# Splitting a gather semaphore, moving the clears, the row copies and the layer norm's centring in a two-layer graph kernel

### What does this kernel compute?

```python
def spline_conv(x, src, dst, pseudo, W, root, bias, n_nodes):
    b0 = _quad_basis(pseudo[:, 0])
    b1 = _quad_basis(pseudo[:, 1])
    B = (b0[:, :, None] * b1[:, None, :]).reshape(pseudo.shape[0], 9)
    x_src = x[src]
    msg = B[:, 0:1] * (x_src @ W[0])
    for k in range(1, 9):
        msg = msg + B[:, k:k + 1] * (x_src @ W[k])
    out = jax.ops.segment_sum(msg, dst, num_segments=n_nodes)
    return out + x @ root + bias

h = relu(spline_conv(x, src, dst, pseudo, W1, root1, b1, N))
h = relu(spline_conv(h, src, dst, pseudo, W2, root2, b2, N))
y = x + h
return (y - mean(y)) / sqrt(var(y) + 1e-5)      # over the 64 channels
```

### Which lines change?

- TensorE begins a layer's dense part when the last addition (`s_add`) is counted, instead of after a one-element memset (`mark`) that VectorE ran behind it.
- The gather semaphore is split by tile group, so `multiply` waits for a group's own gathers just before that group.
- In the middle GpSimd alone clears `acc`, both partition halves, by pairs of chunks; VectorE's clears are gone.
- In the middle VectorE copies the rows out of PSUM (before: ScalarE), and ScalarE makes the high part from the SBUF copy. Layer 1's first one-hot matmuls wait for the chunks that they read, a fifth at a time, instead of all.
- The layer norm's mean is no longer taken from the sum. `x_rows` is centred once on VectorE in the middle (`centre_x`), and the transposes back of layer 1 are matmuls by I - 1/64, so that the relu's rows arrive centred.
- Scaling by the reciprocal deviation is VectorE's (before: GpSimd's). The square root's table is loaded ahead of layer 1's activations; 1/64 goes into the square's scale.

```diff
@@ -324,9 +322,11 @@
                 table = (x, h_dram)[l]
                 if l == 1:
-                    for n, (c, m) in enumerate(CHUNKS):
-                        pool.wait_ge(s_dense, n // 2 + 1)
-                        nc.gpsimd.memset(acc[0:C, :, c * P:(c + m) * P], 0.0).then_inc(s_clear, 1)
+                    for p, ((c, m), (c2, m2)) in enumerate(DENSE_PAIRS):
+                        nodes = slice(c * P, (c2 + m2) * P)
+                        pool.wait_ge(s_dense, p + 1)
+                        nc.gpsimd.memset(acc[:, 0:KH - 1, nodes], 0.0)
+                        nc.gpsimd.memset(acc[0:C, KH - 1, nodes], 0.0).then_inc(s_clear, 1)
                     pool.wait_ge(s_hd, 16 * len(CHUNKS))
@@ -340,7 +340,7 @@
                             pool.indirect_dma_start(xg[:, b % 2, t, :], None, table,
                                                     bass.IndirectOffsetOnAxis(idx[:, b, t:t + 1], 0),
-                                                    ).then_inc(s_gather[b], 16)
+                                                    ).then_inc(s_gather[b][g], 16)
                 if l == 0:
@@ -367,14 +367,6 @@
                                                 ).then_inc(s_gx[l], 16)
-            for n, (c, m) in enumerate(CHUNKS):
-                y = h_rows[:, c:c + m, :]
-                pool.wait_ge(s_rstd, n + 1)
-                if n:
-                    pool.wait_ge(s_fin, n)
-                scale = yrstd[:, c:c + m].rearrange("p (j o) -> p j o", o=1).broadcast_to([P, m, C])
-                nc.gpsimd.tensor_tensor(y, y, scale, ALU.mult).then_inc(s_fin, 1)
-
         @block.scalar
         def _(act):
@@ -419,24 +410,29 @@
                 nc.scalar.activation(src_p[:, to, 0:n], src_b[:, to, 0:n], ACT.Identity, bias=lane[:]).then_inc(s_lane, 1)
-            def keep_rows(n):
+            def keep_high(n):
                 c, m = CHUNKS[n]
-                rows = ps_t[n % 4][0:P, 0:m * C].rearrange("p (j c) -> p j c", c=C)
-                act.wait_ge(s_ht, n + 1)
-                nc.scalar.copy(h_rows[:, c:c + m, :], rows).then_inc(s_hr, 1)
-                split_high(rows, c, m)
+                act.wait_ge(s_hr, n + 1)
+                split_high(h_rows[:, c:c + m, :], c, m)
+
+            def keep_middle(n):
+
+                c, m = CHUNKS[n]
+                split_middle(rest[:, n % 2, 0:m, :], c, m, n + 1)
             def square(n):
                 c, m = CHUNKS[n]
-                act.wait_ge(s_cent, n + 1)
-                nc.scalar.square(ysq[:, n % 2, 0:m, :], h_rows[:, c:c + m, :]).then_inc(s_sq, 1)
+                act.wait_ge(s_hr, len(CHUNKS) + n + 1)
+                if n >= 2:
+                    act.wait_ge(s_var, n - 1)
+                nc.scalar.activation(ysq[:, n % 2, 0:m, :], h_rows[:, c:c + m, :], ACT.Square,
+                                     scale=C ** -0.5).then_inc(s_sq, 1)
             def deviation(n):
                 c, m = CHUNKS[n]
                 act.wait_ge(s_var, n + 1)
-                nc.scalar.activation(ystd[:, c:c + m], yvar[:, c:c + m], ACT.Sqrt, bias=eps[:],
-                                     scale=1.0 / C).then_inc(s_std, 1)
+                nc.scalar.activation(ystd[:, c:c + m], yvar[:, c:c + m], ACT.Sqrt, bias=eps[:]).then_inc(s_std, 1)
             def keep_picked(body, b):
@@ -507,32 +503,31 @@
                                          ACT.Relu, bias=bias[l][half, :]).then_inc(s_relu, 1)
-                for n in range(len(CHUNKS) + 3):
-                    if n < len(CHUNKS) and n % 2 == 0:
+                if l == 1:
+                    nc.scalar.activation(ystd[:, 0:1], eps[:], ACT.Sqrt).then_inc(s_std, 1)
+                    act.wait_ge(s_std, 1)
+                for p in range(len(DENSE_PAIRS) + 1):
+                    pair = lambda back: range(2 * (p - back), 2 * (p - back) + 2) if 0 <= p - back < len(DENSE_PAIRS) else ()
+                    for n in pair(0):
                         activate(n)
-                        activate(n + 1)
-                    if l == 0:
-                        if 2 <= n < len(CHUNKS) + 2:
-                            keep_rows(n - 2)
-                        if n >= 3:
-                            c, m = CHUNKS[n - 3]
-                            split_middle(rest[:, (n - 3) % 2, 0:m, :], c, m, n - 2)
-                    else:
-                        if 2 <= n < len(CHUNKS) + 2:
-                            square(n - 2)
-                        if n >= 3:
-                            deviation(n - 3)
+                    for n in pair(1):
+                        (keep_high, square)[l](n)
+                        if n:
+                            (keep_middle, deviation)[l](n - 1)
+                (keep_middle, deviation)[l](len(CHUNKS) - 1)
         def turn_back(pe, l, n):
...
             pe.wait_ge(s_relu, l * len(CHUNKS) + n + 1)
             if n >= 4:
-                pe.wait_ge((s_hi, s_hr)[l], l * len(CHUNKS) + n - 4 + (2, 1)[l])
+                pe.wait_ge(s_hr, l * len(CHUNKS) + n - 4 + 1)
             for j in range(m):
-                last = nc.tensor.transpose(ps_t[n % 4][0:P, j * C:(j + 1) * C],
-                                           acc[C:2 * C, KH - 1, (c + j) * P:(c + j + 1) * P],
-                                           ident[C:2 * C, C:2 * C])
+                rows, nodes = ps_t[n % 4][0:P, j * C:(j + 1) * C], acc[C:2 * C, KH - 1, (c + j) * P:(c + j + 1) * P]
+                if l == 0:
+                    last = nc.tensor.transpose(rows, nodes, ident[C:2 * C, C:2 * C])
+                else:
+                    last = nc.tensor.matmul(rows, nodes, centre[C:2 * C, :], start=True, stop=True)
             last.then_inc(s_ht, 1)
@@ -573,10 +568,6 @@
             pe.wait_ge(s_ev, NBATCH)
             for l in range(2):
-                if l == 1:
-                    pe.wait_ge(s_hi, len(CHUNKS) + 1)
-                pe.wait_ge(s_parts, l * len(CHUNKS) + 1)
-
                 def pick_fifth(body, b, q):
@@ -593,9 +584,11 @@
                     body = i * Q + (l * BODIES + b)
-                    pe.wait_ge(s_gather[b], i * (16 * GATHERS[b]) + 16 * GATHERS[b] * (l * QUADS + 1))
-                    pe.wait_ge(s_picked, body + 2)
                     for g in range(G):
+                        each = 16 * DMA_TILES[b][g]
+                        pe.wait_ge(s_gather[b][g], i * each + each * (l * QUADS + 1))
+                        if g == G - 1:
+                            pe.wait_ge(s_picked, body + 2)
                         pe.wait_ge(s_rhs[g], body + 1)
                         for u in range(SIZES[g]):
@@ -618,7 +611,12 @@
                 for q in range(FIFTHS):
+                    ready = sum(c < (q + 1) * NQ for c, m in CHUNKS) if l else 0
+                    pe.wait_ge(s_parts, 1 + ready)
                     pick_fifth(l * BODIES, 0, q)
+                if l == 1:
+                    pe.wait_ge(s_hi, len(CHUNKS) + 1)
+                    pe.wait_ge(s_hr, len(CHUNKS))
                 pe.wait_ge(s_blank, l + 1)
                 if l == 0:
@@ -639,9 +637,12 @@
                                                         start=True, stop=True)
                             last.then_inc(s_gm[l], 1)
-                pe.wait_ge(s_acc, l + 1)
+                    pe.wait_ge(s_ga[l], T * WINDOWS)
+                pe.wait_ge(s_add, (l + 1) * T + 1)
                 if l == 0:
                     pe.wait_ge(s_w, 16 * 10)
+                else:
+                    pe.wait_ge(s_centre, 1)
                 for p, pair in enumerate(DENSE_PAIRS):
                     for k in range(KH):
@@ -785,19 +786,23 @@
                 link(nc.vector.tensor_copy(relT[:, T:T + BT], relT[:, 0:BT]))
-            LATE = 2
-
-            def clear(n):
-                c, m = CHUNKS[n]
-                dve.wait_ge(s_dense, n // 2 + 1)
-                nc.vector.memset(acc[C:2 * C, 0:KH - 1, c * P:(c + m) * P], 0.0).then_inc(s_clear, 1)
-
             def chunk_rest(n):
                 c, m = CHUNKS[n]
+                dve.wait_ge(s_ht, n + 1)
+                nc.vector.tensor_copy(h_rows[:, c:c + m, :], ps_t[n % 4][0:P, 0:m * C].rearrange(
+                    "p (j c) -> p j c", c=C)).then_inc(s_hr, 1)
                 if n >= 2:
                     dve.wait_ge(s_parts, n)
                 dve.wait_ge(s_hr, n + 1)
                 split_rest(h_rows[:, c:c + m, :], rest[:, n % 2, 0:m, :], c, m, n + 1)
+
+            def centre_x():
+
+                nc.vector.tensor_scalar(centre[C:2 * C, :], ident[C:2 * C, C:2 * C], -1.0 / C, None, ALU.add)
+                link(nc.vector.tensor_reduce(ysum[:], x_rows[:], AX, ALU.add))
+                link(nc.vector.tensor_scalar(ysum[:], ysum[:], -1.0 / C, None, ALU.mult))
+                mean = ysum[:].rearrange("p (j o) -> p j o", o=1).broadcast_to([P, NB, C])
+                nc.vector.tensor_tensor(x_rows[:], x_rows[:], mean, ALU.add).then_inc(s_centre, 1)
             def chunk_low(n):
@@ -900,7 +906,7 @@
                     dve.wait_ge(s_ev, NBATCH)
```

(86 more changed lines are left out.)

### What did one profiled run look like?

The page is one execution under the profiler, slowest core; times in us unless marked ns, Lnnn a source line. Parts: engine busy times, 40 slices in busy tenths (PEclk is TensorE's granted clock), DMA queues, the critical chain, the costliest instruction groups (busy, mean ns, idle before and its releaser), DMA issues.

```text
span 1481.6 us, 53101 instructions
## 1 busy us (share of the span) xinstructions
PE 1371.0 (93%) x19848; PEld 1319.1 (89%) x19848; DVE 1195.5 (81%) x5042; ACT 189.2 (13%) x420; POOL 1085.6 (73%) x1063
## 2 busy tenths in 40 slices
PE   3799999999999999999689999999999999999975
PEld 2799999999999999999469999999999999999962
DVE  7988887988898878888668888888798888888863
ACT  5300101111010101010130101101010101010002
POOL 8667777777777777777467777777777777777751
PEclk9999999999999999999799999999999999999987
DMA  4111111111211111111021111111111112111110
GB/s 104 25 37 37 39 38 39 37 40 38 42 39 38 39 38 39 37 39 39 14 46 40 38 39 38 39 41 38 37 40 39 39 38 39 37 39 39 34 23 22
DMA packets 59734, 57.04 MB, mean 38 GB/s; under 512 B 28612, under 2 KB 42612, under 8 KB 59483
## 3 DMA queue, kind: packets, MB, share of 16 engines
q0 software_dynamic: 33152, 34.01, 13.2%
q1 hardware_dynamic: 26428, 21.56, 4.9%
HBM read 53.70 MB, written 1.80 MB: 37 GB/s over the span
## 4 chain that ended last, share of the span: by engine, by line
PE 41%; POOL 25%; issue 16%; DVE 9%; DMA 5%; DVEq 1%; ACT 1%; POOLq 0%; SPq 0%
PE bank L586 32%; POOL xg L341 25%; PE bank L604 7%; DVE stage L711 3%; DMA xg<-h_dram,idx 3%; PE bank L648 2%; DVE acc L837 2%; DMA xg<-in_x_dram,idx 2%; DVEq L826 1%; DVE rhs L730 1%; DVE stage L678 1%; DVE basis L306 1%; DMA stage<-in_src_dram 0%; DVEq L837 0%; DVE hot L723 0%
## 5 line engine op out<-in xcount | busy, mean ns | idle before, releaser
L586 PE MATMUL bank<-parts,stage 125*128 125x192 bf16 x13300 | 1121.9, 246 | 19.8 <-DVE stage L711 12.8
L586 PEld LDWEIGHTS bank<-parts,stage 125*128 125x128 bf16 x13300 | 1093.7, 98 | 27.7 <-DVE stage L711 15.5
L711 DVE TENSOR_SCALAR stage<-src_p 125x640 bf16<-125x640 f16 (+1 forms) x2800 | 841.5, 327 | 7.0 <-PE bank L586 4.5
L341 POOL DMA_INDIRECT xg<-in_x_dram,idx x518 | 527.4, 1018 | 171.7 <-issue 163.1
L341 POOL DMA_INDIRECT xg<-h_dram,idx x518 | 519.2, 1002 | 165.2 <-issue 158.8
L837 DVE TENSOR_TENSOR acc<-acc,bank 128x40 f32 x1568 | 298.2, 190 | 218.0 <-PE bank L604 110.4
L604 PEld LDWEIGHTS bank<-rhs,xg 128*64 128x64 f32 x6272 | 196.7, 140 | 61.5 <-issue 46.0
L604 PE MATMUL bank<-rhs,xg 128*64 128x40 f32 (+1 forms) x6272 | 208.1, 228 | 42.0 <-DMA xg<-h_dram,idx 24.1
L445 ACT COPY xg<-bank 128x320 f32<-128x320 f32 x112 | 46.3, 413 | 1204.5 <-PE bank L586 1204.5
L730 DVE TENSOR_TENSOR rhs<-basis,hot 128x504 f32<-128x504 f32 x224 | 143.1, 680 | 14.8 <-DVE hot L723 0.2
L420 ACT ACTIVATE src_p<-src_b,lane 125x640 f16<-125x640 f16 x110 | 88.4, 804 | 2.8 <-issue 2.3
(11 more groups left out here) (74 smaller groups left out, 157.3 us busy)
## 6 DMA issues: line engine op xcount, KB each, us to landing
src_b<-src_dram SPq DMA_DIRECT2D x84, 156.2 KB
xg<-in_x_dram,idx POOLq DMA_INDIRECT x518
xg<-h_dram,idx POOLq DMA_INDIRECT x518
src_b<-src_dram SPq DMA_DIRECT2D x28, 125.0 KB
x_rows<-in_x_dram SPq DMA_DIRECT2D x1, 781.2 KB
stage<-in_edge_attr_dram SPq DMA_DIRECT2D x1, 768.0 KB
h_dram<-h_rows SPq DMA_DIRECT2D x4, 125.0 KB
out_dram<-h_rows SPq DMA_DIRECT2D x4, 125.0 KB
```

Source lines behind the costliest of these rows:

```text
L341: pool.indirect_dma_start(xg[:, b % 2, t, :], None, table, bass.IndirectOffsetOnAxis(idx[:, b, t:t + 1], 0),).then_inc(s_gather[b], 16)
L586: last = nc.tensor.matmul(ps_p[b % 2][:, r, 0:3 * C], pick[:, j, r * E:(r + 1) * E], parts[:, j].rearrange("p n c -> p (n c)"),  start=(j ...
L711: return nc.vector.tensor_scalar(pick[:, j, 0:n], src_p[:, b % 2, 0:n], float(P * j - MID), None, ALU.is_equal)
```

### How long did it take before?

| what | value |
|---|---|
| median of three | 1480.69 us (1480.32 to 1481.96) |
| the profiled execution's own time | 1483.38 us |
| its span in the trace | 1481.6 us |
| TensorE matmul busy | 1371.0 us (93%) |
| VectorE busy | 1195.5 us (81%) |
| GpSimd busy | 1085.6 us (73%) |
| ScalarE busy | 189.2 us (13%) |
| last gather of layer 0 issued | 720.58 us |
| dense part of the middle begins | 731.04 us |
| first gather of layer 1 issued | 759.69 us |
| last gather of layer 1 issued | 1435.46 us |
| dense part of the end begins | 1444.69 us |
| last GpSimd scaling ends | 1472.16 us |

### Faster or slower?

Faster: a run takes 0.66% less time than it did.

The kernel after took 1468.19 us (median of five, 1467.08 to 1472.49), the kernel before 1480.32 us beside it (1477.22 to 1481.96): a ratio of 0.9934, with a 95% interval of 0.9916 to 0.9952. By the medians that is 12.1 us less, where 7.5 had been forecast; the median lies 1.3 us under the stated range. The ratio makes it 9.8 us less, with an interval of 7.1 to 12.4, and the forecast's 7.5 lies inside it: by how much it was too small is not well known.

The account below looks back on a forecast made before the run. GpSimd's gathers were taken to set the pace inside a layer. First gather 5.5 us earlier, 2.6 saved behind the last gather, 0.5 lost at the end: -7.6 us, so 1473.2 us, range 1469.5 to 1477.0.

Parts of the forecast that it names:

- That GpSimd's gathers set the pace inside a layer, so only what moves the first gather or follows the last counts: Inside layers: layer 1 ends earlier only by its first gather's earlier start plus the tail's saving; earlier one-hot matmuls bring nothing.
- That the split saves 2.3 us behind each layer's last gather: Behind each layer's last gather: first group multiplied and added while the last three gathers run, about 2.3 us less each time.
- That releasing the dense part by the last addition saves 1.45 and 0.25 us: Start of the dense part: no wait for `mark` behind the last addition, 1.45 us less in the middle, 0.25 at the end.
- That the middle puts layer 1's first gather 5.5 us earlier in all: Middle: dense part about 3.8 us earlier; without VectorE's clears and with ScalarE relieved, last row copy and first gather 5.5 earlier.
- That the end, from the dense part to the last scaling, becomes 0.5 us longer: End, 27.5 us before: VectorE drops three operations per chunk, gains scaling; centring needs a second pass, table load leaves; 0.5 longer.
- The second pass of the centring: End, on TensorE: the centring matmuls need a second pass, put at some 2 to 3 us.
- That the sum can stop at the last scaling: Kernel's end: the sum counted the middle and the end up to the last scaling, with no term for the stretch behind.

### Why was the prediction right in direction and too small?

The main cause of the measured 12.1 us is the split of the gather semaphore. Put alone into the kernel before it brought 11.1 us (1468.97 us against 1480.07, ratio 0.9933), as much as the whole change (ratio 0.9934); taken out of the kernel after it left 1479.64 us against 1481.21 (ratio 0.9993), so the rest of the change together brings nothing that can be measured. The split works in two ways. The DRAIN of GpSimd, an instruction at the end of the program that the profile's rows leave out, became 6 us shorter (3.12 us instead of 9.16), and this DRAIN is what ended the kernel before; and TensorE starts earlier behind the last gather of each layer (2.5 and 2.4 us).

The two traces differ by 16.2 us: 2.3 up to layer 0's last gather, 3.9 from there to the dense part, 2.8 from there to layer 1's first gather, 1.9 given back between that gather and the last, 2.6 from there to the dense part, 2.0 in the end up to the last scaling, 4.5 behind it.

*That GpSimd's gathers set the pace inside a layer, so only what moves the first gather or follows the last counts.* This held for what bounds the loop: GpSimd runs its gathers with a 0.30 us gap through both layers in every trace. It did not hold that their rate would stay. In the three kernels in which TensorE may begin on a body's first group early, layer 0's last gather starts at 717.3 to 718.3 us; in the five without, at 719.9 to 721.2. The gaps are the same; the gathers themselves took 480.0 to 480.6 us against 482.3 to 483.8 over the same 480. In layer 1 no such pattern shows (480.4 to 482.5 against 479.3 to 484.8). Why gathers are shorter in layer 0 was not tried.

*That the split saves 2.3 us behind each layer's last gather.* This held: with it alone the two segments went from 10.5 to 8.0 and from 9.2 to 6.8 us.

*That releasing the dense part by the last addition saves 1.45 and 0.25 us.* This held: from the split alone to the kernel after, the same segments shrink by another 1.5 and 0.2 us.

*That the middle puts layer 1's first gather 5.5 us earlier in all.* It came 9.0 us earlier in the traces: 2.3 from layer 0's loop, 3.9 from the segment behind it (forecast 3.8), 2.8 from the dense part to the gather (forecast 1.7). Of these 2.8, 1.1 lie in the first dense rows, 10.48 us instead of 11.61, which belong to TensorE's clock and not to the rearrangement (granted clock 0.50 for the first 6.1 us of the dense part in before, for 3.8 in after; the end, below, shows the same); behind those rows the kernels without it took 17.05 us and those with it 15.4, so the rearrangement is worth the 1.7 that were forecast. But the step from an earlier gather to an earlier end failed here: this gather took 3.04 us instead of 0.95. VectorE makes twenty one-hot blocks in a row at that very moment, as its clears are gone and TensorE's earlier one-hot matmuls have freed the blocks' buffers; whether these blocks hold the gather up was not shown, as three gathers beside 25 such blocks in layer 0 took 0.95 us each. With the middle rearranged and nothing else the kernel took 1480.08 us against 1480.07: 1.7 us won ahead of the gather, 2.1 lost in it.

*That the end, from the dense part to the last scaling, becomes 0.5 us longer.* It became 2.0 us shorter, from 27.5 to 25.5. Of this, 1.1 lie in the first dense rows, 11.47 us in before against 10.36 in after: both dense parts began at the lower level of TensorE's clock (1.2 GHz, granted clock 0.50, as in the stretch ahead of them, in which TensorE was busy for 3.2 of 11.1 us in before and 1.7 of 6.6 in after), and in before it lasted 5.8 us into the dense part, in after 3.6. Behind those rows the new layer norm took 15.1 us in all three kernels that have it, the old one with GpSimd's scaling 16.0 in all four, so the layer norm is worth 0.9 us less and not 0.5 more. The second pass of the centring cost what was put on it: 50 matmuls and 6.1 us of TensorE instead of 25 and 3.7.

*That the sum can stop at the last scaling.* This is the step that failed, and the largest of the missed terms. The stretch behind the last scaling has no term in the sum, as if it were fixed; it went from 9.4 to 4.9 us. In before it was GpSimd's DRAIN, which ran 9.16 us past GpSimd's last scaling and 6 us past the stores. Two parts of the change each remove this. With the scalings moved to VectorE alone the drain starts behind the gathers, long before the end, and the kernel took 3.7 us less, although its last scaling came later. With the semaphore split alone the scalings stay on GpSimd, but the drain is 3.12 us long and ends level with the stores. The drain was 9.15 or 9.16 us in all four traces with one gather semaphore per buffer and 3.10 to 3.12 in all four with two, whatever GpSimd did last and whether or not TensorE started early. With the semaphores split but TensorE waiting as before the kernel took 1471.73 us against 1481.21. Since either part suffices, their gains do not add: the layer norm without GpSimd has no drain left to save on top of the split. It even ends less tightly: behind the last scaling the three kernels with the new layer norm took 4.2 to 5.3 us, the three that lost the long drain by the moved scalings or the split alone 3.1 to 3.4. In the three, SyncE took 0.67 to 1.16 us to issue each of its last three stores, in the others 0.26 to 0.45; why was not tried.

What stays open: what in the drain depends on the split. Each of the four old semaphores counts to 4032 or 4480 over the kernel, each of the eight new ones to 3136 or less (16 a gather, times gathers, times 28 bodies); whether the number of semaphores, their counts or something else decides was not tried. Open too is how the kernel after, in which the drain is off the path, still loses 11.5 us by the medians (8.7 by the ratios) when it gets one semaphore per buffer back, and so does not keep even the 3.7 us that moving the scalings brought alone: its trace is 11.2 us longer, 2.3 in layer 0's loop, 2.3 behind each last gather, 0.9 at the end, but 3.5 in layer 1's gathers, which vary from 673.4 to 681.2 us among the eight traces without an order that the kernels explain.

### What carries over to other kernels?

When several transfers fill one buffer and the consumer takes it in parts, a semaphore for each part lets it start on the first while the last is under way; this pays behind the last transfer of a stage even where the transfers set the pace. Read the stretch behind the last useful instruction: if neither an engine nor a transfer is busy there, look for the DRAIN in the raw records, and see whether GpSimd's last work can come earlier. An earlier start can be taken back by what it now runs beside, as with layer 1's first gather: price the first instruction of the moved stage too.

### What did the runs show of the hardware?

GpSimd's DRAIN at the end of the program is no constant: 9.15 to 9.16 us past its last work in four kernels, 3.10 to 3.12 us in four others that differ from them in the gather semaphores. It was the same behind a gather (9.15 and 3.11), a scaling (9.16 and 3.12) and a one-element memset (3.10).

GpSimd needs 0.95 us for most gathers, 1.0 in the mean, but some take much longer, and what VectorE does beside them differs. Layer 1's first gather took 3.04 to 3.10 us where it ran beside twenty one-hot blocks in a row, 0.95 where it ran beside two small memsets; yet three gathers beside 25 such blocks took 0.95 each. The longest two run beside two long multiplications of VectorE, in every trace alike; here that of after:
```profile
61.62 8.38 DVE L304 TENSOR_TENSOR basis<-stage 128x2310 f32<-128x2310 f32 x2
...
62.47 4.12 POOL L341 DMA_INDIRECT xg<-in_x_dram,idx  x1 [0.30 <-issue]
...
66.90 3.79 POOL L341 DMA_INDIRECT xg<-in_x_dram,idx  x1 [0.30 <-issue]
```
Each of the two gathers ends 0.7 us behind the end of one of the two multiplications, as if it had waited for it; no run here moved them apart.
